# Scales spread by SBUF-to-SBUF transfers, x's low halves of sequence 1 on VectorE, and one down product moved by one unit

**Profiler page.** One profiled execution on the slowest core, in us unless ns is written; L12 is line 12 of the kernel. 1 busy time (PEld: TensorE's weight loads), 2 busy tenths in 40 slices (PEclk: granted clock), 3 DMA queues, 4 the chain that ended last, 5 costly groups with the idle time before them and its releaser, 6 DMA issues.

```text
span 117.6 us, 2281 instructions; the slowest of 8 cores (115.6 to 117.6 us)
## 1 busy us (share of the span) xinstructions
PE 107.1 (91%) x858; PEld 61.8 (53%) x858; DVE 92.2 (78%) x182; ACT 51.7 (44%) x93; POOL 41.8 (36%) x40
## 2 busy tenths in 40 slices
PE   6943997999998999999999789997999999999991
PEld 2311886844443444444444244365655566989980
DVE  5309999999999999999999999999799842203041
ACT  5325756322533342333433324689459863331310
POOL 7572722460545555444329528162000000402200
PEclk9999589999999999999999999999999999999999
DMA  2699759535698265797118910000000000000022
GB/s 40 191 207 289 226 113 236 209 99 134 136 126 315 70 132 141 132 210 238 43 49 162 288 47 0 0 6 3 6 0 6 0 0 0 6 0 0 6 86 92
DMA packets 10691, 11.88 MB, mean 101 GB/s; under 512 B 1368, under 2 KB 6936, under 8 KB 10680
## 3 DMA queue, kind: packets, MB, share of 16 engines
q1 hardware_dynamic: 10680, 11.74, 39.2%
HBM read 9.73 MB, written 1.97 MB: 99 GB/s over the span
## 4 chain that ended last, share of the span: by engine, by line
PE 57%; DVE 25%; issue 8%; DMA 5%; SPq 1%; ACT 1%; DVEq 0%
PE bank L795 24%; PE bank L986 17%; DVE bits L605 6%; DMA xs<-in_x 5%; PE bank L935 4%; DVE W L626 4%; PE bank L884 3%; PE bank L876 3%; PE bank L915 3%; DVE x_space L578 3%; DVE qk_space L635 3%; DVE W L620 2%; PE bank L956 2%; DVE mx L660 2%; PE bank L940 1%
## 5 line engine op out<-in xcount | busy, mean ns | idle before, releaser
L795 PE MATMUL bank<-xT,W 128*128 128x512 f16 x192 | 43.7, 379 | 0.0
L392 POOL TENSOR_TENSOR W<-inter,W 128x512 f16<-128x512 f32 x16 | 22.1, 1382 | 29.2 <-ACT W L468 29.2
L795 PEld LDWEIGHTS bank<-xT,W 128*128 128x128 f16 x192 | 18.7, 98 | 20.7 <-DVE inter L679 0.2
L986 PE MATMUL bank<-W 128*128 128x256 f16 x192 | 24.7, 273 | 0.0
L463 ACT ACTIVATE gel<-bank 128x512 f32<-128x512 f32 x16 | 9.5, 597 | 26.6 <-PE bank L795 26.6
L986 PEld LDWEIGHTS bank<-W 128*128 128x128 f16 x192 | 17.5, 98 | 4.2 <-issue 1.9
L660 DVE TENSOR_REDUCE mx<-bank 128x2 f32<-128x512 f32 (+1 forms) x24 | 15.4, 681 | 0.0
L486 ACT ACTIVATE qk_space<-bank 128x512 f32<-128x512 f32 x24 | 13.1, 595 | 4.5 <-DVE bank L687 4.5
L468 ACT ACTIVATE W<-inter 128x512 f16<-128x512 f32 x16 | 10.0, 625 | 7.0 <-DVE inter L679 6.9
L605 DVE TENSOR_SCALAR bits<-code 128x512 int32<-128x512 int32 x24 | 12.7, 571 | 0.0
L687 DVE TENSOR_TENSOR bank<-bank,mask_sb 128x256 f32<-128x256 f32 (+1 forms) x24 | 11.0, 512 | 1.8 <-PE bank L915 1.7
(11 more groups left out here) (73 smaller groups left out, 105.0 us busy)
## 6 DMA issues: line engine op xcount, KB each, us to landing
code<-in_codes SPq DMA_DIRECT2D x12, 256.0 KB, 6.5
scale<-ws_scales SPq DMA_DIRECT2D x10, 256.0 KB, 6.6
stack<-qk_space SPq DMA_DIRECT2D x4, 256.0 KB, 5.2
w_space<-in_qkv_wT SPq DMA_DIRECT2D x3, 256.0 KB, 7.2
ks<-stack SPq DMA_DIRECT2D x12, 64.0 KB, 2.5
qs<-stack SPq DMA_DIRECT2D x12, 64.0 KB, 2.4
xs<-in_x SPq DMA_DIRECT2D x2, 256.0 KB, 5.0
out<-res SPq DMA_DIRECT2D x4, 128.0 KB, 1.7
```

Of the source, the lines that this page charges most:

```text
L392: nc.gpsimd.tensor_tensor(inter16(n, 1), inter32(n), inter16(n, 0), ALU.subtract).then_inc(inter_low, 1)
L795: last = mm(dst, lhs(a, pl), rhs(a, pr), start=start and n == 0, stop=stop and n == len(terms) - 1, skip_group_check=True)
L986: last = mm(out_sums(s4, tail), inter16(n, pl)[:, s4 // 2, (s4 % 2) * P:(s4 % 2 + 1) * P], W[:, par, pr, cols], start=n == 0 and s4 % 2 == ...
```

**Timings so far.**

| what | value |
|---|---|
| time, median of 2 runs | 120.35 us (120.1 to 120.6) |
| time of the profiled execution | 119.76 us, span 117.6 us |
| spans of the 8 cores | 115.6 to 117.6 us |
| granted TensorE clock of the cores | 0.985 on five, 0.999 to 1.000 on three |
| PE busy | 107.1 us (91%) |
| VectorE (DVE) busy | 92.2 us (78%); in 12 to 72 us, 59.55 us of 60 |
| PE busy in 36 to 72 us | 34.46 us of 36 |
| slice of scales, issue to landing | 6.6 us (256 KB) |
| granted clock in 12 to 18 us | 0.72 |
| one product for W on VectorE (L620), at 23.59 us and at 29.86 us | 2.43 us and 0.68 us |
| low half of q and k of sequence 1 on GpSimd (L387), at 23.25 us | 2.21 us |
| low half of one x tile: VectorE (L590), GpSimd (L372) | 0.42 us, 0.67 to 0.78 us |

**Task.**

```python
xn = _layernorm(x, axis=-1)
x = x + attn(xn) + ffn(xn)
# attn: T=256, C=256, 16 heads of 16, rope by a product with emb, causal softmax
qkv = xn @ qkv_w.T + qkv_b
q, k = _rope(q), _rope(k)
scores = where(causal, q @ k.T / sqrt(D), -inf)
attn = softmax(scores) @ v @ out_w.T + out_b
# ffn: 4-bit codes, one scale for each block of 32, MLP_DIM 2048
W = LUT[codes] * scales          # gate, up, down
out = (gelu_tanh(xn @ Wg.T) * (xn @ Wu.T)) @ Wd.T
```

**Change tried.** Slices 0 and 1 of the scales no longer go through TensorE and ScalarE, and none goes through DRAM: each is spread by a DMA that reads the row in SBUF sixteen times. The matrices `pick` and the copies fall away. The weights of q are loaded ahead of x of sequence 1, the codes 4 and 5 ahead of the stack's stores. On VectorE the statistics of sequence 1 come after the low half of q's weights, and VectorE makes the low halves of x of token groups 2 and 3, which GpSimd made before. `keep_v` comes before the weights of slice 1. On GpSimd `low_of_x(1)` comes before the split of the scales, and the low half of the output weights and the sum of x and the output bias come after the last tile. On TensorE the second down product beside one unit goes from unit 3 to unit 2.

```diff
@@ -199,16 +193,6 @@
 
         block = ctx.enter_context(nc.Block())
 
-        def scale_there(s):
-
-            if s < SPREAD:
-                return scale_kept, 2 * (s + 1)
-            return scale_in[s % SCALE_SLOTS], (s // SCALE_SLOTS + (s % SCALE_SLOTS >= SPREAD)) * 16
-
-        def spread_banks(s):
-
-            return (bProj[2:4], bV)[s]
-
         def x_tokens(group):
 
             return slice(group * P, (group + 1) * P) if group < 2 else slice(T, 2 * T)
...
@@ -269,8 +257,8 @@
                 if s >= SCALE_SLOTS:
                     sp.wait_ge(w_high, s - SCALE_SLOTS + 1)
                     sp.wait_ge(w_low, s - SCALE_SLOTS + 1)
-                s0 = ws_scales[0, 0, s, 0, :]
-                src = bass.AP(s0.tensor, s0.offset, [[2 * NW, P // 8], [0, 8], [1, 2 * SW]])
+                rows = P // 16 * SLICES
+                src = sc16[s:rows:SLICES].rearrange("a p n -> a (p n)").unsqueeze(1).broadcast_to([P // 16, 16, 2 * SW])
                 sp.dma_start(scale[:, s % SCALE_SLOTS, :, :].rearrange("p s n -> p (s n)"), src)\
                     .then_inc(scale_in[s % SCALE_SLOTS], 16)
 
...
@@ -304,35 +292,32 @@
             load_x(0)
             sp.dma_start(sc[:, :], scales.rearrange("a (s n) -> (a s) n", n=SW)).then_inc(scales_in, 16)
             sp.dma_start(idh[:, :], id_f16).then_inc(idh_in, 16)
+            load_w(0, wqk_loaded[0])
             load_x(1)
-            for third in range(2):
-                cols = slice(third * C, (third + 1) * C)
-                sp.dma_start(wqkv_in[:, :, cols], qkv_wT[:, :, cols]).then_inc(wqk_loaded[third], 16)
+            load_w(1, wqk_loaded[1])
             load_codes(0)
             sp.dma_start(qb[:, :], qkv_b).then_inc(qb_in, 16)
             sp.dma_start(emb_sb[:, :], emb).then_inc(emb_in, 16)
-            sp.dma_start(wqkv_in[:, :, 2 * C:3 * C], qkv_wT[:, :, 2 * C:3 * C]).then_inc(wv_loaded, 16)
+            load_w(2, wv_loaded)
             load_codes(1)
             sp.wait_ge(scale_split, 4)
-            for twin in range(2):
-                sp.dma_start(ws_scales[:, twin].rearrange("a s p n -> a s (p n)"),
-                             sc16[:, :, :].rearrange("r p n -> r (p n)")).then_inc(scales_out, 16)
+            load_scales(0)
+            load_scales(1)
             load_codes(2)
+            load_scales(2)
+            sp.dma_start(mask_sb[:, :], masks[:, P:]).then_inc(const_in, 16)
             sp.dma_start(vb[:, :], v_b.partition_broadcast(P)).then_inc(const_in, 16)
-            sp.dma_start(mask_sb[:, :], masks[:, P:]).then_inc(const_in, 16)
-            sp.wait_ge(scales_out, 2 * 16)
-            load_scales(2)
             load_codes(3)
             load_scales(3)
+            load_codes(4)
+            load_codes(5)
             sp.wait_ge(qk_high, 1)
             store_stack(0, 0)
             sp.wait_ge(qk_low[0], 2)
             store_stack(0, 1)
             load_stack(0, 0)
             load_stack(0, 1)
-            load_codes(4)
             load_scales(4)
-            load_codes(5)
             sp.wait_ge(qk_high, 2)
             store_stack(1, 0)
             sp.wait_ge(qk_low[1], 1)
...
@@ -402,37 +387,25 @@
                 nc.gpsimd.memset(ks[y * SIDE + 32:(y + 1) * SIDE, :, :, :].bitcast(F32), TWO_ONES).then_inc(ks_filled, 1)
                 pool.wait_ge(ks_filled, y + 1)
             rstd_of_x(0)
-            pool.wait_ge(idh_in, 16)
-            for s in range(SPREAD):
-                rows = P // 16 * SLICES
-                nc.gpsimd.tensor_copy(pick[0:rows, s, :].rearrange("p (a k) -> p a k", k=16),
-                                      idh[0:rows, s:rows:SLICES].unsqueeze(2).broadcast_to([rows, P // 16, 16]))\
-                    .then_inc(pick_ready, 1)
+            low_of_x(1)
             split_scales()
-            low_of_x(1)
             rstd_of_x(1)
             pool.wait_ge(qb_in, 16)
             nc.gpsimd.tensor_scalar(qbs[:, :], qb[:, :], WSA, None, ALU.mult).then_inc(qb_scaled, 1)
-            low_of_x(2)
-            low_of_x(3)
             low_of_first_k()
             for n in range(NTILES):
                 if n == 0:
                     low_of_second_qk()
                 if n >= 1:
                     low_of_inter(n - 1)
-                if n == 13:
-
-                    pool.wait_ge(wo_high, 1)
-                    nc.gpsimd.tensor_tensor(wo[:, :, 1, :], wo_in[:, :, :], wo[:, :, 0, :], ALU.subtract).then_inc(wo_low, 1)
-                if n == 11:
-
-                    pool.wait_ge(ob_in, 16)
-                    for tt in range(SUB):
-                        pool.wait_ge(x_low[tt], 1)
-                    nc.gpsimd.tensor_tensor(xs[:, :, :], xs[:, :, :], ob[:, :].unsqueeze(1).broadcast_to([P, SUB, C]),
-                                            ALU.add).then_inc(xres_ready, 1)
             low_of_inter(NTILES - 1)
+            pool.wait_ge(wo_high, 1)
+            nc.gpsimd.tensor_tensor(wo[:, :, 1, :], wo_in[:, :, :], wo[:, :, 0, :], ALU.subtract).then_inc(wo_low, 1)
+            pool.wait_ge(ob_in, 16)
+            for tt in range(SUB):
+                pool.wait_ge(x_low[tt], 1)
+            nc.gpsimd.tensor_tensor(xs[:, :, :], xs[:, :, :], ob[:, :].unsqueeze(1).broadcast_to([P, SUB, C]),
+                                    ALU.add).then_inc(xres_ready, 1)
             low_of_att(0)
             low_of_att(1)
             low_of_att(2)
...
@@ -466,12 +439,6 @@
             def high_of_inter(n):
                 act.wait_ge(inter_ready, n + 1)
                 nc.scalar.activation(inter16(n, 0), inter32(n), ACT.Copy).then_inc(inter_high, 1)
-
-            def keep_scale(s):
-
-                act.wait_ge(scale_spread, s + 1)
-                for part in range(2):
-                    nc.scalar.activation(scale[:, s, part, :], spread_banks(s)[part][:, :], ACT.Copy).then_inc(scale_kept, 1)
 
             def keep_shT(b):
                 act.wait_ge(shT_ready, b + 1)
...
@@ -515,10 +482,8 @@
             high_of_wqkv(1, wqk_high)
             keep_xT(1, 0)
             keep_xT(1, 1)
-            keep_scale(0)
             act.wait_ge(wv_loaded, 16)
             high_of_wqkv(2, wv_high)
-            keep_scale(1)
             keep_xT(2, 0)
             keep_xT(2, 1)
             high_of_qk(0)
...
@@ -615,7 +580,7 @@
                 nc.vector.tensor_scalar(val[:, s % 2, :, :], top, CODE_MASK, None, ALU.bitwise_and).then_inc(val_ready, 1)
 
             def high_of_weights(s):
-                dve.wait_ge(*scale_there(s))
+                dve.wait_ge(scale_in[s % SCALE_SLOTS], (s // SCALE_SLOTS + 1) * 16)
                 dve.wait_ge(val_ready, s + 1)
                 nc.vector.tensor_tensor(W[:, :, 0, slice_cols(s)], val[:, s % 2, :, :].bitcast(F16),
                                         scale[:, s % SCALE_SLOTS, 0, :].unsqueeze(1).broadcast_to([P, 2, SW]), ALU.mult)\
...
@@ -710,18 +675,20 @@
 
             stats_of_x(0)
             moments_of_x(0)
-            stats_of_x(1)
             high_of_x(0)
             all_of_x(0)
             high_of_x(1)
+            all_of_x(1)
             low_of_x(0)
-            all_of_x(1)
+            low_of_wqkv(0, wqk_high, 1, wqk_low)
+            stats_of_x(1)
             moments_of_x(1)
-            low_of_wqkv(0, wqk_high, 1, wqk_low)
             low_of_wqkv(1, wqk_high, 2, wqk_low)
             for tt in range(2, SUB):
                 high_of_x(tt)
+            for tt in range(2, SUB):
                 all_of_x(tt)
+                low_of_x(tt)
             code_bits(0)
             code_values(0)
             dve.wait_ge(emb_in, 16)
...
@@ -736,11 +703,11 @@
             rope(1, 1)
             code_bits(1)
             code_values(1)
-            high_of_weights(1)
-            low_of_weights(1)
             dve.wait_ge(const_in, 2 * 16)
             keep_v(0)
             keep_v(1)
+            high_of_weights(1)
+            low_of_weights(1)
             for n in range(NTILES):
                 if n in (SHIFT0, SHIFT1):
                     shift(n // SHIFT1)
...
@@ -796,16 +763,6 @@
                               stop=stop and n == len(terms) - 1, skip_group_check=True)
                 return last
 
-            def spread_scale(s):
-
-                if s == 0:
-                    pe.wait_ge(scale_split, 4)
-                rows = P // 16 * SLICES
-                pe.wait_ge(pick_ready, s + 1)
-                for part in range(2):
-                    last = mm(spread_banks(s)[part][:, :], pick[0:rows, s, :], sc16[:, part, :], start=True, stop=True)
-                last.then_inc(scale_spread, 1)
-
             def transpose_x(group, part):
                 tokens = x_tokens(group)
                 w = tokens.stop - tokens.start
...
@@ -1014,7 +971,6 @@
             warm_up(WARM_MORE)
             transpose_x(1, 1)
 
-            spread_scale(0)
             for pair in range(2):
                 pe.wait_ge(wqk_low, pair + 1)
                 for tt in range(2):
...
@@ -1025,16 +981,12 @@
```

(16 more changed lines are left out.)

**Effect.** Run time went up by 0.62%.

The kernel became 0.6% slower: 121.01 us (median of 41 runs) against 120.12 us (median of 40 runs of the kernel before beside them), ratio 1.0062, 95% interval 1.0041 to 1.0082. The forecast was 117.0 us.

A forecast was written before the change was run, and what follows sets the result against it. Inputs and VectorE were taken to set the order up to about 24 us, TensorE from there. Gains of 2.3 + 0.9 - 0.4 + 0.5 = 3.3 us off 120.35 gave about 117.0 us, range 115.0 to 119.0.

The forecast's parts named there:

- a gain of 2.3 us at the start: Start, up to the first gate product: earlier TensorE work reaches the end if VectorE keeps up, 2.3 us gained.
- The forecast's way to a slower kernel: Scales of slices 0 and 1: SBUF-reading transfers land late or crowd out codes and stack, VectorE late, 122.5 us; chance 0.05.
- The start: First projection near 10 us instead of 12.46, first gate product at about 21 us instead of 23.63.
- The product for W of slice 1: VectorE at the start: this 2.43 us product, otherwise 0.68 us, comes after keep_v and should be stretched less.
- The middle: Sum of x and bias on GpSimd moves out, ending stretched code operations and TensorE's 0.97 us wait: about 0.9 us gained.
- What the sum of x and the bias gives back at its new place: Beside the masks and exponentials, the moved sum on GpSimd was taken to cost 0.4 us.
- The slack that the forecast assumed: VectorE was said to have slack beside the masks and exponentials, where the sum now falls; no size given for it.
- The down product at unit 2: TensorE ahead of unit 3: the product fills most of the 0.66 us wait for an exponential, 0.5 us gained.

**Why the forecast of 117.0 us was wrong.**

The step that failed is the first: the forecast let a gain of 2.3 us at the start run through to the end, on the condition that VectorE keeps up. The change did start TensorE earlier, but its list of loads put two transfers in front of the one that the critical chain needed next, the store of q and k. That delay was not a term of the sum. On the slowest core the first gate product started 1.0 us earlier and the first scores 1.85 us later (34.64 against 32.79 us). From there to the first shifted scores 1.7 us were gained, and from those to the end 0.5 us were lost, which gives a span of 118.3 us against 117.6.

**Main cause: the loads of codes 4 and 5 were issued ahead of the store of sequence 0's q and k.** They carry 256 KB each and are needed only later, while the first scores wait for the stored rows, which come back from DRAM. The forecast counted earlier starts on TensorE and VectorE and did not ask what the reordered loads would collide with. With these two loads alone put back behind, the changed kernel went from ratio 1.0062 to 0.981, 3.0 us faster; with only the load of codes 5 put back, 1.9 us faster; and the kernel before with only these two loads moved early took 124.2 us, 3.7% more. The first scores of the changed kernel waited 0.2 to 2.8 us for the rows, and the store took 6.0 us in the mean of eight cores against 4.4 before. The Trainium skill, "DMA: Bandwidth & Descriptors", section "Queues, rings and completion order", says that on each DMA engine the descriptors of one queue are consumed in ring order. The traces of the two slowest cores agree in direction: 6.7 us to landing behind three loads of codes, 2.2 us behind one. But with the two loads behind it the store took from 2.3 to 6.6 us over cores and executions. Part of that goes with its issue: of eight cores of one execution, four that issued it at 17.7 to 18.3 us took 4.3 to 5.4 us, and four at 19.2 to 19.4 us took 2.3 to 2.9 us. The rest no run here explains.

**The forecast's way to a slower kernel named the wrong transfer.** It feared the loads of scales that read eight rows of SBUF sixteen times over. The kernel before, whose scales come from DRAM, lost 4.4 us when only the two loads were moved early, and the changed kernel with the SBUF scales kept and only the loads put back was 1.9% faster than the kernel before. The SBUF reads were not the cause. The effect that was feared, transfers that crowd out the stack, was the right one.

**The wait can cost more than its length.** TensorE's granted clock fell on some cores after long waits. In the run that moved only the sum of x and the bias later, seven cores waited 2.1 to 3.1 us for the rows; the four whose clock fell took 116.5 to 117.0 us, the three others 114.9 to 115.3 us. The metric is the slowest of eight cores, so one such core is enough. In the changed kernel's executions the slowest core took 118.9 us in the mean and the fastest 115.5, 3.4 us apart; with the two loads put back they lay 1.6 us apart. How much of the 3.0 us is the clock and how much the late rows themselves, no run separates.

**The start, forecast at 2.6 us for the first gate product, was mis-sized.** It measured 1.0 us on the slowest core and 1.1 us in the mean of the eight. The first projection did move from 12.46 to 10.38 us, but the next ones waited for k's weights and the copies of x behind them (1.19 us, to 12.42 us), and x of sequence 1 landed 1.8 us later (10.3 against 8.6 us). Had the rows come in time, this start would not have run through in full either: with the two loads put back TensorE waited up to 0.68 us for VectorE's first maximum right after the first scores.

**The product for W of slice 1 was forecast to be stretched less, and was on six of the eight cores:** 1.29 to 1.35 us against 2.43 us. On the slowest core it took 2.50 us, and on one more the low half behind it took 2.62 us. On those two ScalarE had stood 3.23 and 4.09 us for the value bias, whose load took 8.6 and 8.1 us, before it came to the high half that GpSimd waits for, and so GpSimd's low half of q and k fell beside the products again. The codes' loads are not all that delays the value bias: with them put back, ScalarE still stood 1.8 to 2.3 us for it on four cores. What the stretch costs in the end, no run shows.

**The middle was right in its mechanism.** The sum of x and the bias on GpSimd left the place where it stretched two code operations to 3.63 us, and the 0.97 us wait for a maximum went with it. From the first scores to the first shifted scores the slowest core took 39.96 us against 41.64. Another 0.58 us of these 1.7 us is the wait for VectorE's first maximum, which fell away behind the late rows and is back at 0.67 us where the rows are in time. That part was not in the forecast.

**What the sum of x and the bias gives back at its new place was mis-sized:** 0.4 us forecast, 1.0 us measured. Behind the last tile the sum stretches two code operations from 0.75 to 2.46 us, the masks wait behind them in VectorE's list, and the exponentials 1.95 us for the masks. Moving it 20 us further on was worth 1.0 us both alone (1.0062 to 0.9978) and beside the loads put back (0.981 to 0.9725); from the first shifted scores to the end TensorE then took 42.5 us instead of 43.7. The slack that the forecast assumed was too small: on the slowest core of the kernel before, VectorE was idle for 0.9 of the 8 us from 80 to 88 us, and the stretch is 1.7 us. So the sum on GpSimd was moved from a place that cost about 1 us to another that cost 1 us. The Trainium skill, "SBUF — State Buffer", section "SBUF: two separate sides", says that GpSimd and VectorE share a port pair, VectorE in an operation of a two-port mode or with two SBUF inputs, and that the one that starts first holds it to its end while the other is blocked. The trace agrees: in both kernels the first of the two code operations begins 0.3 to 0.5 us into the sum of 2.4 us and ends 0.3 us after it.

**The down product at unit 2** filled the 0.66 us wait for an exponential as forecast, but brought nothing to the end: with the product put back at unit 3 the ratio was 1.0047 against 1.0062. The delay by the bias sum came next and absorbed it. With the sum moved on, the stretch from the first shifted scores to the end is 0.7 us shorter than in the kernel before (42.5 against 43.2 us), which is about the 0.5 us forecast; the move alone was not run.

With both faults mended, the two loads behind the store and the sum late, the kernel took 116.68 us, 2.75% or 3.3 us under the kernel before. That this equals the forecast's 3.3 us is chance, since the terms differ: in that profile the first scores start 0.4 us earlier in the mean than before (31.8 against 32.2 us) where 2.3 us were forecast for the start, from there to the first shifted scores up to 1.7 us are gained where 0.9 were forecast, and no loss for the sum is left.

**What to carry to other kernels.**

When a change reorders the loads, write down for each transfer on the critical chain what is now issued just ahead of it; "early enough" for a prefetch that is not urgent should mean behind the next urgent store, not before it. An operation that blocks another engine doesn't become free by moving it: look in the new place for the operations it will hold up and for what stands behind them in the same list. And a wait of TensorE can cost more than its length, on one core of eight, through the clock.

**What the runs showed of the hardware.**

- Two 256 KB loads issued some 3 us or less ahead of a 256 KB store lengthened it from a mean of 4.4 to 7.3 us in the kernel before, and cost 4.4 us in the end.
- With one and the same order of loads the store took 2.3 to 2.9 us on the four cores that issued it at 19.2 to 19.4 us and 4.3 to 5.4 us on the four that issued it at 17.7 to 18.3 us.
- After waits of 2.1 to 3.1 us TensorE's granted clock fell on four of seven cores in one execution. These four took 1.5 to 1.7 us longer from the first scores to the first shifted scores than the three others (41.5 to 41.7 against 40.0 us). On one of them it fell at once, and the eight matmuls of the first scores took 0.61 us instead of 0.40.
- A 2.37 us sum on GpSimd stretched two integer operations of VectorE from 0.75 to 2.46 us.
